# Perceiver cross-attention: more PSUM banks for the maxima in the first and last steps

**Trace summary.** One profiled execution on the slowest core, in us unless ns is written; L12 is line 12 of the kernel. 1 busy time (PEld: TensorE's weight loads), 2 busy tenths in 40 slices (PEclk: granted clock), 3 DMA queues, 4 the chain that ended last, 5 costly groups with the idle time before them and its releaser, 6 DMA issues.

```text
span 558.5 us, 19637 instructions
## 1 busy us (share of the span) xinstructions
PE 522.7 (94%) x8420; PEld 472.2 (85%) x8420; DVE 389.6 (70%) x732; ACT 347.8 (62%) x688; POOL 90.0 (16%) x75
## 2 busy tenths in 40 slices
PE   7878899999999999999999999999998989776997
PEld 7767789999999999999999999999887768645786
DVE  5476568778777878777777877777765327857674
ACT  3421258778778788778878787877755740071563
POOL 5642010111111111111011111110000000034000
PEclk9896679999999999999999999999999999879899
DMA  6977688777869799787969788776670039910000
GB/s 190 144 132 131 92 196 140 129 140 129 139 130 149 118 138 154 131 142 118 151 119 153 129 142 143 127 126 98 111 195 5 2 130 370 374 32 0 1 1 9
DMA packets 44630, 70.65 MB, mean 127 GB/s; under 512 B 6784, under 2 KB 15104, under 8 KB 44416
## 3 DMA queue, kind: packets, MB, share of 16 engines
q1 hardware_dynamic: 44304, 69.02, 64.8%
q10 hardware_dynamic: 240, 0.39, 0.5%
HBM read 30.53 MB, written 0.13 MB: 55 GB/s over the span
## 4 chain that ended last, share of the span: by engine, by line
PE 86%; DVE 9%; ACT 3%; issue 1%; POOL 0%; DMA 0%; SPq 0%; DVEq 0%
PE bank L712 16%; PE bank L695 16%; PE bank L615 13%; PE bank L597 13%; PE maxima L638 12%; DVE stepmax L1083 3%; PE bank L994 3%; PE maxima L978 2%; PE bank L720 2%; PE bank L978 2%; ACT probs L410 1%; PE bank L742 1%; PE bank L564 1%; PE bank L544 1%; PE bank L987 1%
## 5 line engine op out<-in xcount | busy, mean ns | idle before, releaser
L1083 DVE TENSOR_REDUCE stepmax<-maxima 128x2 f32<-128x512 f32 x392 | 257.2, 687 | 100.7 <-PE maxima L638 96.5
L410 ACT ACTIVATE probs<-bank 128x512 f32<-128x512 f32 x392 | 212.9, 595 | 84.5 <-PE bank L695 84.5
L597 PE MATMUL bank<-cparts,wk 64*128 64x256 f32 x1104 | 185.0, 298 | 0.9 <-DVE kst L1074 0.9
L615 PE MATMUL bank<-wv,cparts 64*128 64x256 f32 x1104 | 178.2, 297 | 0.4
L597 PEld LDWEIGHTS bank<-cparts,wk 64*128 64x128 f32 x1104 | 153.7, 197 | 1.9 <-DVE kst L1074 1.8
L615 PEld LDWEIGHTS bank<-wv,cparts 64*128 64x128 f32 x1104 | 152.9, 196 | 1.8 <-PE bank L615 1.6
L638 PE MATMUL maxima<-kT,qM 64*128 64x256 f32 x784 | 132.8, 312 | 8.7 <-DVE stepmax L1083 8.0
L695 PE MATMUL bank<-qmat,kT 64*128 64x128 f32 x1568 | 116.9, 268 | 3.4 <-ACT probs L410 2.5
L695 PEld LDWEIGHTS bank<-qmat,kT 64*128 64x128 f32 x1568 | 105.9, 189 | 8.7 <-ACT probs L410 5.9
L638 PEld LDWEIGHTS maxima<-kT,qM 64*128 64x128 f32 x784 | 91.5, 192 | 24.4 <-DVE stepmax L1083 12.4
L324 POOL TENSOR_TENSOR cparts<-ctxT,cparts 128x512 fp32r<-128x512 f32 x49 | 62.9, 1283 | 302.9 <-ACT cparts L370 302.9
(11 more groups left out here) (206 smaller groups left out, 339.8 us busy)
## 6 DMA issues: line engine op xcount, KB each, us to landing
kT<-kst SPq DMA_DIRECT2D x291, 128.0 KB, 4.6
ctxT<-in_ctxT SPq DMA_DIRECT2D x49, 256.0 KB, 5.8
w<-in_w SPq DMA_DIRECT2D x24, 512.0 KB, 10.0
bias<-in_biases SPq DMA_DIRECT2D x1, 1024.0 KB, 6.5
kT<-kst ACTq DMA_DIRECT2D x3, 128.0 KB, 5.1
qmat<-maxT SPq DMA_DIRECT2D x24, 8.0 KB
w_xk<-in_w_xk SPq DMA_DIRECT2D x1, 256.0 KB, 3.2
w_xq<-in_w_xq SPq DMA_DIRECT2D x1, 256.0 KB, 3.8
```

The costliest lines, as they stand in the source:

```text
L410: act.activation(probs[k % PROBS][:, :, :], sc_bank[k % 3][:, :].rearrange("p (h q) -> p h q", q=P), ACT.Exp).then_inc(S["exp_ready"], 1)
L597: last = pe.matmul(k_bank[:, cols], wk[rows, pw, c, t * P:(t + 1) * P], cparts[n % 2][rows, pc, c, :], start=not swapped and i == 0, stop= ...
L615: last = pe.matmul(v_bank[:, cols], cparts[n % 2][rows, pc, c, j * P:(j + 1) * P], wv[rows, pw, c, :], start=not swapped and i == 0, stop= ...
L1083: dve.tensor_reduce(heads[:, 2 * m:2 * m + 2], mx_bank[a][:, :].rearrange("p (i k) -> p i k", i=2), AX_X, ALU.max).then_inc(S["mx_read"], 1)
```

**Starting point.**

| | before |
|---|---|
| three runs | 558.14, 559.63, 554.11 us (median 558.14) |
| profiled execution | 560.27 us, its span 558.5 us |
| TensorE, busy | 522.7 us (94%) |
| VectorE, busy | 389.6 us (70%), of it 257.2 us in 392 reductions of 687 ns for the maxima |
| ScalarE, busy | 347.8 us (62%), of it 212.9 us in 392 exponentials of 595 ns |
| granted clock, 52 to 60 us | 0.65 |
| granted clock, 60 to 67 us | 0.58 |
| granted clock, 403 to 410 us | 1.00 |
| DMA share, 52 to 60 us | 0.76 |
| DMA share, 100 to 150 us | 0.82 |

**Reference program.**

```python
q = query_states @ Wq.T + bq          # 128 x 256
k = key_value_states @ Wk.T + bk      # 12544 x 256
v = key_value_states @ Wv.T + bv
# ... split into 16 heads, q scaled by 0.25
scores = jnp.einsum('bhqd,bhkd->bhqk', q, k)
attn = jax.nn.softmax(scores, axis=-1)
ctx = jnp.einsum('bhqk,bhkd->bhqd', attn, v)
# ...
x = x + xattn(layernorm(x), ctx_1024)
x = x + linear_attention(layernorm(x))
x = x + causal_attention_and_moe(layernorm(x))
```

**Change tried.** In steps 0 to 4 a unit of maxima is now two banks wide and has both halves of the array's rows; units alternate between the banks of the maxima and two banks of the scores, four units a step, each read by one reduction. The projections are ordered anew around them. In steps 46 to 48 every second unit of maxima uses the banks of keys and values, and the filler matmuls (`fill`) are gone. From step 49 on the scores use a fourth bank, that of the keys. There both chunks of weighted values stand between the second and the third score call, with two transposes of a block's sums behind them. Those transposes rotate over three banks, not four.

```diff
+def units_ahead(n):
+    early = min(n, LAG)
+    return EARLY_UNITS * early + UNITS * (n - early)
+
+def score_banks(k):
+    late = k >= 8 * (NS - LAG)
+    return [(k + a) % (4 if late else 3) for a in range(2)]
...
+        sc = ctx.enter_context(nc.psum_tensor("scores", [P, 1536], F32))
...
-        turn_bank = [B[1], B[2], B[3], B[0]]
+        late_bank = sc_bank + [B[0]]
+
+        turn_bank = [B[2], B[3], B[1]]
...
             def max_product(n, u, i):
-                a, p, unit = u % 2, u // 2 * 2 + i, UNITS * n + u
-                if i == 0 and unit >= 2:
+                a, m, unit = u % 2, u // 2, units_ahead(n) + u
+                p, late = 2 * m + i, n + 3 >= NS
+                if i == 0 and late and m >= 2:
+                    pe.wait_ge(S["mx_read"], unit - 3)
+                elif i == 0 and late and m == 1:
+                    if n + 3 == NS:
+                        pe.wait_ge(S[("kl_ready", "val_ready")[a]], NS)
+                    else:
+                        pe.wait_ge(S["mx_read"], unit - 3)
+                elif i == 0 and late and n + 3 > NS:
+                    pe.wait_ge(S["mx_read"], unit - 3)
+                elif i == 0:
                     pe.wait_ge(S["mx_read"], unit - 1)
...
+                bank = (k_bank, v_bank)[a] if late and m % 2 else mx_bank[a]
...
+            def early_maxima(n, m):
+                unit = units_ahead(n) + m
+                if m == 0 and n == 0:
+                    keys_placed(0)
+                if unit >= 2:
+                    pe.wait_ge(S["mx_read"], unit - 1)
+                for i in range(2):
+                    for a, rows in enumerate((top, low)):
+                        p = 2 * m + i
+                        last = pe.matmul((mx, sc)[m % 2][:, 512 * a + i * SK:512 * a + (i + 1) * SK], qM[rows, p, :],
+                                         kT[rows, n % RING, p, :], start=True, stop=True)
+                    if i == 0 and m == 0:
+                        pe.wait_ge(S["cl_ready"], n + 4)
+                last.then_inc(S["mx_done"], 1)
...
             def scores(n, s):
-                if k >= 2:
+                if k == 0:
+                    pe.wait_ge(S["mx_read"], units_ahead(LAG))
+                elif n < NS - LAG or k == 8 * (NS - LAG) + 2:
                     pe.wait_ge(S["exp_ready"], k - 1)
+                elif k == 8 * (NS - LAG):
+                    pe.wait_ge(S["exp_ready"], k)
+                else:
+                    pe.wait_ge(S["exp_ready"], k - 2)
...
                 if t < LAG:
-                    maxima_both(t, 0)
-                    maxima(t, 2)
-                    maxima(t, 3)
+                    early_maxima(t, 0)
+                    early_maxima(t, 1)
...
                     project_both(t + 3, False, 0, 6)
-                    maxima(t, 4)
+                    early_maxima(t, 2)
                     project_both(t + 3, False, 6, 12)
-                    maxima(t, 5)
-                    project_both(t + 3, True, 0, 6)
-                    maxima(t, 6)
-                    project_both(t + 3, True, 6, 12)
-                    maxima(t, 7)
+                    project_both(t + 3, True, 0, 4)
+                    early_maxima(t, 3)
+                    project_both(t + 3, True, 4, 12)
                     continue
                 if t < NS:
                     maxima_both(t, 0)
+                    if t + 3 > NS:
+                        maxima_both(t, 1)
...
                     else:
                         if t + 3 == NS:
-                            pe.wait_ge(S["kl_ready"], NS)
-                            pe.wait_ge(S["val_ready"], NS)
-                        fill(4)
+                            maxima_both(t, 1)
+                        scores(n, 0)
+                        maxima_both(t, 2)
                         scores(n, 1)
-                        fill(2)
-                        maxima_both(t, 2)
-                        fill(2)
+                        maxima_both(t, 3)
                         scores(n, 2)
-                        fill(4)
-                        maxima_both(t, 3)
                         scores(n, 3)
                     continue
...
                 if n < NS:
                     scores(n, 0)
+                    scores(n, 1)
                 if t > NS:
+                    weighted_values(n - 1, 0)
                     weighted_values(n - 1, 1)
                 if n < NS:
-                    scores(n, 1)
-                    if 4 + 2 * (t - NS) < NB - 1:
-                        turn_part(4 + 2 * (t - NS))
+                    for b in range(4 + 2 * (t - NS), 6 + 2 * (t - NS)):
+                        if b < NB - 1:
+                            turn_part(b)
                     scores(n, 2)
-                    weighted_values(n, 0)
                     scores(n, 3)
-                    if 5 + 2 * (t - NS) < NB - 1:
-                        turn_part(5 + 2 * (t - NS))
...
+            def early_max(n, m):
+                dve.wait_ge(S["mx_done"], units_ahead(n) + m + 1)
+                heads = stepmax[:, n - first_step(block_of(n)), :].rearrange("q (a p) -> q a p", a=2)
+                both = (mx, sc)[m % 2][:, 0:1024].rearrange("p (a i k) -> p a i k", a=2, i=2)
+                dve.tensor_reduce(heads[:, :, 2 * m:2 * m + 2], both, AX_X, ALU.max).then_inc(S["mx_read"], 1)
```

More of the change, by code:

```diff
@@ L32 @@
 UNITS = 8
+EARLY_UNITS = 4
 GROUPS = 4
@@ L208, in perceiver_layer @@
         mx_bank = [mx[:, 0:512], mx[:, 512:1024]]
-        B = B + mx_bank + [ctx.enter_context(nc.psum_tensor(f"bank{i}", [P, 512], F32)) for i in range(4, 8)]
+        sc = ctx.enter_context(nc.psum_tensor("scores", [P, 1536], F32))
+        B = B + mx_bank + [sc[:, 512 * i:512 * (i + 1)] for i in range(3)]
+        B = B + [ctx.enter_context(nc.psum_tensor("weighted", [P, 512], F32))]
         k_bank, v_bank, sc_bank, pv_bank = B[0], B[1], B[4:7], B[7]
-        turn_bank = [B[1], B[2], B[3], B[0]]
+        late_bank = sc_bank + [B[0]]
+        turn_bank = [B[2], B[3], B[1]]
         ident = const[:, C_ID:C_ID + P]
@@ L409, in exponential @@
                     act.wait_ge(S["pv_done"], (k - PROBS) // GROUPS + 1)
-                act.activation(probs[k % PROBS][:, :, :], sc_bank[k % 3][:, :].rearrange("p (h q) -> p h q", q=P),
+                act.activation(probs[k % PROBS][:, :, :], (late_bank if n >= NS - LAG else sc_bank)[score_banks(k - q % 2)[q % 2]][:, :].rearrange("p (h q) -> p h q", q=P),
                                ACT.Exp).then_inc(S["exp_ready"], 1)
@@ L631, in max_product @@
             def max_product(n, u, i):
-                a, p, unit = u % 2, u // 2 * 2 + i, UNITS * n + u
-                if i == 0 and unit >= 2:
+                a, m, unit = u % 2, u // 2, units_ahead(n) + u
[10 more added lines that the diff above has]
+                elif i == 0:
                     pe.wait_ge(S["mx_read"], unit - 1)
                 rows = (top, low)[a]
-                last = pe.matmul(mx_bank[a][:, i * SK:(i + 1) * SK], qM[rows, p, :], kT[rows, n % RING, p, :],
+                bank = (k_bank, v_bank)[a] if late and m % 2 else mx_bank[a]
+                last = pe.matmul(bank[:, i * SK:(i + 1) * SK], qM[rows, p, :], kT[rows, n % RING, p, :],
                                  start=True, stop=True)
@@ L641, in max_product @@
                     last.then_inc(S["mx_done"], 1)
-            def maxima(n, u):
-                for i in range(2):
-                    max_product(n, u, i)
+            def early_maxima(n, m):
[4 more added lines that the diff above has]
+                    pe.wait_ge(S["mx_read"], unit - 1)
+                for i in range(2):
+                    for a, rows in enumerate((top, low)):
[5 more added lines that the diff above has]
+                last.then_inc(S["mx_done"], 1)
             def maxima_both(n, m):
-                if m == 0 and (n == 0 or n + 2 >= NS):
+                if m == 0 and n + 2 >= NS:
                     keys_placed(n)
@@ L661, in maxima_both @@
                 max_product(n, 2 * m + 1, 1)
[L663 to L669, removed]
             def turn_max(b):
@@ L694, in scores @@
                     for a, rows in enumerate((top, low)):
-                        last = pe.matmul(sc_bank[(k + a) % 3][:, r * P:(r + 1) * P], kT[rows, n % RING, p, j * P:(j + 1) * P],
+                        last = pe.matmul((late_bank if n >= NS - LAG else sc_bank)[score_banks(k)[a]][:, r * P:(r + 1) * P], kT[rows, n % RING, p, j * P:(j + 1) * P],
                                          qmat[b % 2][rows, p, :], start=True, stop=True)
@@ L726, in turn_part @@
                     pe.wait_ge(S["ld_small"], 64)
-                    pe.wait_ge(S["val_ready"], NS)
+                    pe.wait_ge(S["mx_read"], units_ahead(NS) - 3)
                 if b == 1:
[L729 to L733, removed]
+                    pe.wait_ge(S["mx_read"], units_ahead(NS) - 2)
+                if b == 2:
+                    pe.wait_ge(S["mx_read"], units_ahead(NS))
```

(26 more changed lines are left out.)

**Predicted.** TensorE and VectorE handing two banks of maxima back and forth were taken to bound the first five steps. Sum: 558.1 - 8 - 4 - 1.5 = 544.6 us; likeliest 545, range 538 to 554.

**Effect.** The kernel now needs 1.0% less time.

| | before | after |
|---|---|---|
| median of 20 runs | 557.66 us | 554.15 us |
| lowest to highest | 550.87 to 560.24 us | 547.23 to 558.54 us |
| profiled execution, its span | 560.27, 558.5 us | 547.41, 545.6 us |
| its mean granted clock | 0.957 | 0.972 |

The kernel became faster by about 1%, ratio 0.990 with a 95% interval of 0.987 to 0.993, a fraction of what was forecast.

What follows compares the result with a forecast made beforehand.

Steps and rivals of the forecast that it cites:

- First steps: Steps 0 to 4: 7.0 to 7.4 us a step expected in place of 9.1, so five steps save about 8 us.
- 2.3 us of every step as waits for the banks of maxima: First five steps: of 9.1 us a step, 6.8 are projection matmuls and the remaining 2.3 waits on the banks.
- four reductions for eight: First steps: VectorE's eight reductions of 0.69 us become four of an estimated 1.2 us, 5.7 us with the key row.
- 6 to 7 us of transfers a step: First steps: the queue that places keys and its transfers need some 6 to 7 us a step by DMA share.
- Steps 46 to 48: TensorE's wait for a 1.30 us reduction goes: about 1.2 us a step, 3.5 in all, plus 0.5 from earlier last maxima.
- other side: Late steps: without filler TensorE's clock might fall, ending near 567 us; slower by over 1% got 0.08.
- Steps 49 to 53: After step 48: steps with two transposes 6.2 us against 5.9, those with none 5.0; about 1.5 us gained in all.

**Why the prediction was wrong.**

The forecast was 545 us, 13 below the kernel before, within 538 to 554. The kernel took 554.15, 3.5 below 557.66, just outside the range. The main cause: the new work of the last steps, which was booked as 5.5 us of gain, costs time. With the first steps' change alone the kernel took 547.8 us, with the last steps' change alone 563.3, and the kernel before 558.7 beside them. Two things in the last steps do it. One is the lump: both chunks of weighted values and two transposes in one piece between the second and third score call. The other is the filler (matmuls of no use to the result, which kept TensorE busy in its waits), which the forecast's sum gave up at no cost. Both act in good part through TensorE's granted clock: at a mean clock of 0.975 the changed kernel took 547.2 us (one run), no worse than the 547.7 to 548.0 of the first steps' change alone, but 12 of its 20 runs are at 0.957 or below.

- **First steps, forecast 8 us saved: the size right, the reason in good part wrong.** Alone they save 10.8 us. A step fell from 9.1 to 7.3 us, within the 7.0 to 7.4 forecast. The forecast had 2.3 us of every step as waits for the banks of maxima; the trace has 4.9 us of them in four steps, 1.2 a step. They went, but waits for the keys' bank came in their place (5.6 us in four steps), and TensorE's idle time rose from 6.3 to 7.5 us. What fell is its busy time: from 5.75 to 4.60 us in a step at full clock (7.37 us long before, 6.29 after), and the four steps ran at a granted clock of 0.88 in place of 0.77. At a mean clock of 0.975 for both, the first steps' change is worth 5.3 to 6.2 us; the rest of the 10.8 came with the clock, which the forecast did not count here. So that the step came out in its range was partly luck. The forecast also counted on four reductions for eight, and they do take the estimated 1.22 us; but with four banks and two reductions per pair the kernel took 547.5 us, the same. What shortens the busy time is not separated: extra banks, both halves of the array's rows at once for all maxima (before, six of the eight units of a step used one half each), and a new order of the projections came together. The Trainium skill (PSUM — Partial Sum Buffer, Terms) has that two engines may not be on one bank at once, in the same 32 partitions; the waits of the trace are where the kernel obeys this. The floor is open too. VectorE taking the keys before the first maxima cut TensorE's wait for them from 7.5 to 3.4 us, but the steps only by 0.3 us each (the kernel from 543.8 to 540.3, with overlapping intervals), and the DMA engines' share was 1.03 there. The forecast's 6 to 7 us of transfers a step fits a share of 0.95 over steps of 7.3 us.
- **Steps 46 to 48, forecast 4 us saved: mechanism right, a price left out.** VectorE's reduction left the chain, and a step at full clock is 7.0 us (first score calls at 394.06 and 401.08), as forecast, in place of 8.2. Measured by taking the new maxima out again, they are worth 2.2 us when filler stays. But the filler went too, and the sum put that at nothing. Taken out of the kernel before alone, it costs 6.1 us (564.1 against 558.0), with the mean clock at 0.945 in place of 0.960 and the weighted values of steps 47 and 48 at 3.54 us in place of 1.87. In all five profiles without filler there, weighted values slowed in those steps (2.49 to 3.54 us); in none of the nine profiles with filler, that of before included. The forecast had this as its other side, but gave it a chance of 0.08 and an all-or-nothing price, near 567 us. It comes in part and in most runs: put back into the changed kernel with its lump, filler brought 553 to 554 us down to 548.9 by the medians: all its runs were below 550.5 us, 18 of the changed kernel's 26 above.
- **Steps 49 to 53, forecast 1.5 us saved: wrong in sign, and the step that failed most.** The 1.5 us does not follow from the forecast's own prices. Steps 49 to 51 have two transposed blocks, step 52 one and only step 53 none; with 6.2 us for the steps with two and 5.0 for the one with none, against 5.9 before, hardly anything is gained. The price of a step with two was right, 6.2 us forecast and 6.30 measured; the step with one is 5.86 us (score calls at 428.21 and 434.07). The last step, which was to take 5.0, took 7.4 us to the end of the weighted sums (434.07 to 441.43), of which, as an estimate from the same matmuls at full clock (3.08 against 1.87, and 1.05 against 0.67 for the score call before), a stretch at the lower clock makes 1.6. From the first score call of step 49 to that end the kernel before took 30.1 us (424.34 to 454.42), the changed one 31.6 (409.84 to 441.43) in one of its fastest runs, so about 30 without that stretch. A kernel with the fourth score bank, filler and the old order took 27.4 (411.18 to 438.62), and the same with the lump 33.2 (411.26 to 444.43). So the fourth bank pays, and the lump gives it back and more. With the lump ahead of the third score call ScalarE waits 11.1 us in this stretch, against 8.4 in the kernel before and 5.1 with the old order and the fourth bank. TensorE then waits for ScalarE in turn, busy 3.96 of 5 us where the lump runs, and in many runs its clock falls: with filler and steps 46 to 48 at full clock, two of the four lumps still took 3.26 and 3.15 us for the 1.87 us of weighted values. The old order instead of the lump makes 544.4 us of 553.1 without filler, and 543.8 of 548.9 with it. Of these 5.1 us the length of three steps (6.30, 6.30 and 5.86 against 5.54 each, at full clock) explains 1.8 and the two slow lumps 2.7.
- **The sum.** From 543.8 us (new maxima, filler, old order) the lump adds 5.1 and the missing filler 4 to 5, which gives the 553 to 554 measured.

The Trainium skill (TensorE: Matmul & The Clock Gate, HAM oscillation — how this bites in real kernels) has it that waits for transfers between groups of matmuls throttle the clock, so that the next group starts slow. Its waits are longer than the work between them. Here 1.00 fell to 0.50 after a stretch in which TensorE was busy 3.71 of 5 us, with no idle spell over 0.78 us. That is nearer to its next section (A second HAM failure mode: psum-queue depth-cycling), where short idle spells between groups do the same.

Open: until step 49 the changed kernel and the one with the old order behind are the same, yet filler in steps 46 to 48 is worth 4 to 5 us before the lump and 0.6 before the old order. A clock lost there probably comes back sooner under dense work than under the lump; that is argued, not shown.

**What to carry to other kernels.**

Price a shorter wait and the matmuls that fill it separately: filler that looks like waste may hold the clock for the steps behind it, and filler with a stationary operand of zeros, added into a bank that is in use, can stay when its own bank is given away. When a bank is added to end a wait, look at what the engine will wait for next: here the idle time of the first steps only changed its cause. When work is reordered for an extra buffer, count how long the engine behind goes without input; a fourth bank helps little if 2.9 us of other work stand in one piece before the next score call. And look at the spread of a kernel's runs against their granted clock before comparing two profiles: these two differed by 12.9 us where the medians differed by 3.5.

**What the runs showed of the hardware.**

Fewer instructions made a kernel slower: without 72 filler matmuls it took 6.1 us more, because the granted clock fell from 2.4 to 1.2 GHz in steps that have gaps (0.50 from 400 to 405 us). The same kernel does not get the same clock in each run: the changed one had means from 0.948 to 0.975, the kernel before 0.957 to 0.978 on one chip. The time follows: a straight line through 41 runs of the kernel before falls by 3.4 us for each 0.01 of mean clock. One reduction over two banks (128x1024) took VectorE 1.22 us, against 0.69 for one bank.
